# Layer 0's stage borders: first gathers moved into the block before, a wait for row stores moved to their reader, shared weights loaded in two parts

**Profile.** The page is one execution under the profiler, slowest core; times in us unless marked ns, Lnnn a source line. Parts: engine busy times, 40 slices in busy tenths (PEclk is TensorE's granted clock), DMA queues, the critical chain, the costliest instruction groups (busy, mean ns, idle before and its releaser), DMA issues. The chain is left out here.

```text
span 1808.1 us, 35172 instructions
## 1 busy us (share of the span) xinstructions
PE 1652.4 (91%) x11320; PEld 1006.2 (56%) x11323; DVE 1154.0 (64%) x1699; ACT 850.2 (47%) x1616; POOL 328.8 (18%) x526
## 2 busy tenths in 40 slices
PE   5897999999997999696999799999999999998988
PEld 5564666666665789543999344444444444444435
DVE  5762222222222577585665789999999899998863
ACT  3411222222222332343444177777777777776772
POOL 0002222222222343004630101111111111111100
PEclk9999999999998999798999599999999999999999
DMA  5621111111112121375743434444444444445524
GB/s 179 233 81 35 44 44 46 46 44 46 44 46 80 47 61 55 115 263 206 201 142 110 91 61 79 79 79 79 79 79 79 79 79 79 79 90 99 127 70 136
DMA packets 108621, 167.82 MB, mean 93 GB/s; under 512 B 23013, under 2 KB 72293, under 8 KB 108141
## 3 DMA queue, kind: packets, MB, share of 16 engines
q1 hardware_dynamic: 90588, 132.39, 28.5%
q0 software_dynamic: 10512, 28.72, 6.8%
q10 hardware_dynamic: 7424, 5.35, 0.9%
HBM read 119.45 MB, written 46.42 MB: 92 GB/s over the span
## 5 line engine op out<-in xcount | busy, mean ns | idle before, releaser
L1809 ACT ACTIVATE prob<-ps_attn 128x512 f32<-128x512 f32 x1024 | 556.0, 595 | 235.1 <-PE ps_attn L1735 162.3
L1839 DVE TENSOR_REDUCE top<-ps_attn 128x2 f32<-128x1024 f32 x512 | 601.1, 1219 | 65.2 <-PE ps_attn L1704 33.3
L1728 PE MATMUL ps_attn<-q_stack,k_stack 54*128 54x512 f32 (+3 forms) x1408 | 261.2, 412 | 42.7 <-ACT prob L1809 16.2
L1728 PEld LDWEIGHTS ps_attn<-q_stack,k_stack 54*128 54x128 f32 x1408 | 119.0, 186 | 309.8 <-ACT prob L1809 262.7
L1748 PE MATMUL ps_attn<-prob,v_stage 128*32 128x512 f32 x2048 | 276.0, 611 | 2.6 <-DVE o_stage L1889 2.6
L1704 PE MATMUL ps_attn<-k_stack,q_stack 52*128 52x512 f32 (+3 forms) x1408 | 217.2, 385 | 16.7 <-DVE top L1839 6.1
L1008 DVE TENSOR_TENSOR hidden<-silu,ps_routed 128x512 f32<-128x512 f32 x71 | 48.8, 687 | 210.8 <-PE ps_routed L929 210.8
L1704 PEld LDWEIGHTS ps_attn<-k_stack,q_stack 52*128 52x128 f32 x1408 | 130.4, 194 | 39.3 <-DVE top L1839 23.3
L929 PE MATMUL ps_routed<-wg,rows_t 128*128 x284 | 135.6, 600 | 0.9 <-ACT rows_t L972 0.5
L938 PE MATMUL ps_routed<-wd,hidden_t 128*128 x568 | 134.3, 379 | 1.0 <-DVE hidden_t L1013 1.0
L929 PE MATMUL ps_routed<-wu,rows_t 128*128 x284 | 133.4, 592 | 0.0
(11 more groups left out here) (287 smaller groups left out, 2453.6 us busy)
## 6 DMA issues: line engine op xcount, KB each, us to landing
k_stack<-k_dram SPq DMA_DIRECT2D x192, 128.0 KB
y_rows_dram<-y_rows SPq DMA_DIRECT2D x71, 128.0 KB, 1.7
xn_rows_dram<-xn_stage SPq DMA_DIRECT2D x64, 128.0 KB, 1.7
wi_raw<-in_wi SPq DMA_DIRECT2D x8, 1024.0 KB, 5.3
wo_raw<-in_wo SPq DMA_DIRECT2D x8, 1024.0 KB
q_dram<-qk_part SPq DMA_DIRECT2D x16, 512.0 KB, 3.5
k_dram<-qk_part SPq DMA_DIRECT2D x16, 512.0 KB, 3.5
q_stack<-q_dram SPq DMA_DIRECT2D x64, 128.0 KB
```

The source lines that it names most:

```text
L1728: last = T.matmul(ps[:, banks[h], a - half * 512:b - half * 512], ks[s][tile, side, kb * P:(kb + 1) * P].bitcast(F22), qs[s][tile, a:b].bi ...
L1809: nc.scalar.activation(prob[kb % 2][:, c, :], ps[:, SCORE_BANKS[u % 3], :], ACT.Exp, scale=UNIT[c % 2]).then_inc(exp_ready, 1)
L1839: V.reduce_max(top[:, half, :, qb], ps[:, 2 * half:2 * half + 2, :], AX.X).then_inc(s1_read, 1)
```

**Starting point.**

| what | us |
|---|---|
| time, median of 3 runs (lowest, highest) | 1819.23 (1813.68, 1820.24) |
| time of the profiled execution | 1809.93 |
| span of the profile | 1808.1 |
| PE busy over the span | 1652.4 (91%) |
| first block: last group of one-hot tiles made by DVE | 136.69 to 139.63 |
| first block: PE's output matmuls for the last group, first and second half | 136.49 to 138.43, 140.48 to 142.47 |
| PE idle ahead of its first work in the second block | 5.44 |
| PE idle ahead of its first work in the third block | 10.44 |
| routed block, PE busy of the 402.80 between 152.20 and 555.00 | 401.65 |
| shared block, PE busy of the 135.00 between 575.00 and 710.00 | 125.89 |

**Computes.**

```python
xn = _layernorm(x, axis=-1)
x = x + scan(xn, W_in, b_in, A_log, W_out, b_out) + ffn(xn, ...)

def ffn(x, Wg_s, Wu_s, Wd_s, Wg, Wu, Wd, Wr, rb):
    shared = expert(x, Wg_s, Wu_s, Wd_s)        # silu(x @ Wg.T) * (x @ Wu.T) @ Wd.T
    probs = sigmoid(einsum('bsh,eh->bse', x, Wr) + rb)
    scores, idx = top_k(probs, 2)
    cw = (one_hot(idx, 8) * scores[..., None]).sum(-2)
    out = shared
    for e in range(8):
        out = out + cw[..., e:e+1] * expert(x, Wg[e], Wu[e], Wd[e])
    return out
```

**Modification.**

1. The transfer targets of the gathers (`rows`, `row_tokens`) outlive the second block. POOL issues the first two gathers at the end of the first block, as soon as `token` is there. For that, PE places the last two groups of one-hot tiles before the last group's `out`, and DVE makes `token` before it adds the last two groups to X.
2. SP no longer waits for the last row stores at the end of the second block; POOL waits for them in the third block, ahead of its first gather.
3. The shared gate and up weights come in two transfers each (the first 128 columns, then the other 384), where there were four each of 128 columns; ACT cuts the first columns as soon as these have landed, where it waited for all columns of a matrix.
4. The first addition of the bias to X on POOL stands alone at the start of the second block; an unused tile is gone.

```diff
         @block.gpsimd
         def _(pool):
             nc.gpsimd.memset(b3[:], 0.0).then_inc(cleared, 1)
             nc.gpsimd.memset(w3[:], 0.0).then_inc(cleared, 1)
+            pool.wait_ge(token_ready, 1)
+            for s in range(XN):
+                pool.wait_ge(xn_stored[s], stored(NT // XN - 1))
+            for s in range(2):
+                weights["start"]["gather"](pool, s, s)
...
                 out(g)
-                place(g - 1)
-            place(GROUPS - 1)
-            nc.tensor.matmul(ps_table, const["ones"], zeros[:], start=False, stop=True).then_inc(table_done, 1)
+                if g < GROUPS - 1:
+                    place(g - 1)
+                if g == GROUPS - 2:
+                    place(GROUPS - 2)
+                    place(GROUPS - 1)
+                    nc.tensor.matmul(ps_table, const["ones"], zeros[:], start=False, stop=True).then_inc(table_done, 1)
...
                 if g + 2 < NC // W:
                     one_hots(g + 2)
-            dve.wait_ge(table_done, 1)
-            step(V.tensor_copy(T[:, 0:2 * NB], ps_table))
-            step(V.scalar_tensor_tensor(route["token"][:, 0:NB], table[:, 1, :], float(P), table[:, 0, :], ALU.mult, ALU.add))
+                if g == NC // W - 3:
+                    dve.wait_ge(table_done, 1)
+                    step(V.tensor_copy(T[:, 0:2 * NB], ps_table))
+                    step(V.scalar_tensor_tensor(route["token"][:, 0:NB], table[:, 1, :], float(P), table[:, 0, :], ALU.mult, ALU.add))
+                    dve.sem_inc(token_ready, 1)
...
-            for i in range(IC):
-                for name, sem in (("g", loaded[0]), ("u", loaded[1])):
-                    sp.dma_start(raw[name][:, :, columns(i)], w[name][:, :, columns(i)]).then_inc(sem, 16)
-            sp.dma_start(raw["d"][:], w["d"]).then_inc(loaded[2], 16)
+            for n, cols in enumerate((slice(0, P), slice(P, I0))):
+                for name in ("g", "u"):
+                    sp.dma_start(raw[name][:, :, cols], w[name][:, :, cols]).then_inc(loaded[name][n], 16)
+            sp.dma_start(raw["d"][:], w["d"]).then_inc(down_loaded, 16)
...
+            for sem, count in rows_stored:
+                pool.wait_ge(sem, count)
             by_twos(pool, GROUPS, gather)
...
-                for name, parts, sem in (("g", wg, loaded[0]), ("u", wu, loaded[1])):
-                    act.wait_ge(sem, 16 * IC)
+                for name, parts in (("g", wg), ("u", wu)):
+                    if i < 2:
+                        act.wait_ge(loaded[name][i], 16)
                     nc.scalar.copy(parts["high"][:, :, columns(i)], raw[name][:, :, columns(i)]).then_inc(w_high, 1)
...
+def routed_start(signals, m, route, xn_dram, nc):
+
+    ids = [m.sb(f"row_tokens{s}", [P, 1], I32) for s in range(2)]
+    xg = [m.sb(f"rows{s}", [P, D]) for s in range(2)]
+    ids_ready, gathers, gathered = signals.sem("ids_ready"), signals.sem("gathers"), signals.gather_sems("gathered", 2)
+
+    def gather(pool, i, s):
+        nc.gpsimd.tensor_copy(ids[s][:], route["token"][:, bass.ds(i, 1)]).then_inc(ids_ready, 1)
+        pool.wait_ge(ids_ready, i + 1)
+        pool.sem_inc(gathers, 1)
+        nc.gpsimd.indirect_dma_start(xg[s][:], None, xn_dram, bass.IndirectOffsetOnAxis(ap=ids[s][:, 0:1], axis=0)
+                                     ).then_inc(gathered[s], 16)
...
             store(BLOCKS0 - 1, 0, BLOCKS0 // 2)
-            sp.wait_ge(y_stored[0], stored(BLOCKS0 // 2))
-            sp.wait_ge(y_stored[1], stored(BLOCKS0 // 2 - 1))
...
-            with pool.Fori(0, NT) as j:
+            pool.wait_ge(bias_loaded, 16)
+            add_bias(0)
+            with pool.Fori(1, NT) as j:
                 for s in range(2):
                     gather(j * 2 + s, s, j)
-                pool.wait_ge(bias_loaded, 16)
-                nc.gpsimd.tensor_tensor(X[:, bass.ds(j, 1), :].rearrange("p o d -> p (o d)"), X[:, bass.ds(j, 1), :].rearrange("p o d -> p (o d)"),
-                                        bo[:], ALU.add)
+                add_bias(j)
```

More of the change, by code:

```diff
@@ L231, in norm_route_and_scan @@
         dest = m.sb(f"dest0", [P, NC])
-        keep = m.sb(f"keep0", [P, NC])
         row_i = m.sb(f"row_i0", [P, NC], I32)
@@ L245, in norm_route_and_scan @@
         first_tables, rest_tables = m.sem("first_tables_loaded"), m.sem("rest_tables_loaded")
-        totals_read, early_used = m.sem("totals_read"), m.sem("early_tiles_used")
+        totals_read, early_used, token_ready = m.sem("totals_read"), m.sem("early_tiles_used"), m.sem("token_ready0")
         wz = m.sb("w_z", [P, HC, D])
@@ L641, in _, with shared_expert @@
                     one_hots(g + 2)
-            dve.wait_ge(table_done, 1)
-            step(V.tensor_copy(T[:, 0:2 * NB], ps_table))
-            step(V.scalar_tensor_tensor(route["token"][:, 0:NB], table[:, 1, :], float(P), table[:, 0, :], ALU.mult, ALU.add))
-def shared_expert(nc, signals, X, xnT, w, route, y_dram, stats):
+                if g == NC // W - 3:
[3 more added lines that the diff above has]
+                    dve.sem_inc(token_ready, 1)
+def shared_expert(nc, signals, X, xnT, w, route, y_dram, stats, rows_stored):
     N = 512
@@ L668, in shared_expert @@
         first_added, back_added = m.sem("back_first_added"), m.sem("back_added")
-        loaded = m.sems("shared_w_loaded", 3)
+        loaded = {name: m.sems(f"shared_w{name}_loaded", 2) for name in ("g", "u")}
+        down_loaded = m.sem("shared_wd_loaded")
         w_high, w_low, x_high, x_low = m.sem("shared_w_high"), m.sem("shared_w_low"), m.sem("shared_x_high"), m.sem("shared_x_low")
@@ L765, in _ @@
             for i in range(IC):
-                for name, parts, sem in (("g", wg, loaded[0]), ("u", wu, loaded[1])):
-                    act.wait_ge(sem, 16 * IC)
+                for name, parts in (("g", wg), ("u", wu)):
+                    if i < 2:
+                        act.wait_ge(loaded[name][i], 16)
                     nc.scalar.copy(parts["high"][:, :, columns(i)], raw[name][:, :, columns(i)]).then_inc(w_high, 1)
-            act.wait_ge(loaded[2], 16)
+            act.wait_ge(down_loaded, 16)
             nc.scalar.copy(wd["high"][:], raw["d"][:]).then_inc(w_high, 1)
@@ L840, in _ @@
             software_pipelined(dve, GROUPS, gated, add)
+def routed_start(signals, m, route, xn_dram, nc):
[8 more added lines that the diff above has]
+                                     ).then_inc(gathered[s], 16)
+    return {"gather": gather, "rows": xg, "gathered": gathered}
 def routed_experts(nc, signals, X, w, route, xn_dram, y_dram, const):
@@ L849, in routed_experts @@
         wg, wu, wd, w_loaded = w["wg"], w["wu"], w["wd"], w["loaded"]
-        ids = [m.sb(f"row_tokens{s}", [P, 1], I32) for s in range(2)]
-        xg = [m.sb(f"rows{s}", [P, D]) for s in range(2)]
+        xg, gathered = w["start"]["rows"], w["start"]["gathered"]
         xt = [m.sb(f"rows_t{s}", [P, HC, P]) for s in range(2)]
@@ L856, in routed_experts @@
         yr = [m.sb(f"y_rows{s}", [P, D]) for s in range(2)]
-        ids_ready, gathers, gathered = m.sem("ids_ready"), m.sem("gathers"), m.gather_sems("gathered", 2)
         xt_done, xt_ready, g_done, u_done = m.sem("rt_xt_done"), m.sem("rt_xt_ready"), m.sem("rt_g_done"), m.sem("rt_u_done")
@@ L886, in gather, with add_bias @@
                 pool.wait_ge(xt_done, reusable(i))
[L887 to L891, removed]
-            with pool.Fori(0, NT) as j:
+                w["start"]["gather"](pool, i, s)
+            def add_bias(j):
+                nc.gpsimd.tensor_tensor(X[:, bass.ds(j, 1), :].rearrange("p o d -> p (o d)"), X[:, bass.ds(j, 1), :].rearrange("p o d -> p (o d)"),
+                                        bo[:], ALU.add)
+            pool.wait_ge(bias_loaded, 16)
+            add_bias(0)
+            with pool.Fori(1, NT) as j:
                 for s in range(2):
                     gather(j * 2 + s, s, j)
-                pool.wait_ge(bias_loaded, 16)
-                nc.gpsimd.tensor_tensor(X[:, bass.ds(j, 1), :].rearrange("p o d -> p (o d)"), X[:, bass.ds(j, 1), :].rearrange("p o d -> p (o d)"),
-                                        bo[:], ALU.add)
+                add_bias(j)
             by_twos(pool, BLOCKS0 - 1 - 2 * NT, gather, first=2 * NT)
@@ L1024, in _ @@
             turned(BLOCKS0 - 1, 0, 0)
+    return [(y_stored[0], stored(BLOCKS0 // 2)), (y_stored[1], stored(BLOCKS0 // 2 - 1))]
 RANK_AFTER = 7
@@ L2206, in program @@
                           "from": {n: by_expert(a[n]) for n in ("wg", "wu", "wd")}}
+                    ew["start"] = routed_start(signals, me, route, xn_dram, nc)
                     norm_route_and_scan(nc, signals, tiles(a["x"]), X, stats, xnT, xn_dram, chunks(a["wr0"]), const["rb0"], const, route, tables0,
@@ L2209, in program @@
                                         ew, experts)
-                    routed_experts(nc, signals, X, ew, route, xn_dram, y_dram, const)
```

(3 more changed lines are left out.)

**Predicted.** PE was taken to bound the routed and shared blocks almost alone, so earlier PE starts count. 3.2 + 1.2 + 5.0 - 0.3 = 9.1 us, from 1819.2 to 1810.1; predicted 1810 us, range 1804 to 1815.

**Effect.** Change in run time: -0.46%.

| | us |
|---|---|
| before, median of 9 runs (lowest, highest) | 1816.65 (1813.68, 1820.24) |
| after, median of 9 runs (lowest, highest) | 1809.44 (1804.11, 1812.84) |
| ratio after to before, 95% interval | 0.9954 (0.994 to 0.9967) |
| profiled executions: before, after | 1809.93, 1810.33 |

By the ratio the kernel became 0.46% faster, 8.4 us of 1816.65 (the medians alone differ by 7.2). The two profiled executions alone would say that nothing was won. So the traces are compared stage by stage here, and not span by span.

The account below looks back on a forecast made before the run.

Parts of the forecast that it names:

- where I had 4.4: First border, scan's block to routed experts: 3.2 us from an earlier PE start plus 1.2 us for the clock.
- where I had 4.7: Second border, before the shared expert's block: 5.0 us from an earlier PE start, less 0.3 us for late down weights.
- PE's start at 575.1: Second border: PE begins the shared block at about 575.1 and not 580.10, 5.0 us won.
- The 0.3 us that I charged for late down weights: Shared block: down weights land late and ACT takes them before its first silu, which may give back 0.3 us.
- the first border's 3.2 us: First border: earlier token table and gathers let PE begin the first expert at about 149.0, not 152.22; 3.2 us won.
- ends before the second rows land: First block: about 1.4 us longer, with last output matmuls and additions behind the table, but over before the second gather's rows land.
- four microseconds behind the second gather: First border: the first expert's matmuls begin four microseconds after the second gather's issue at about 144.9, so at about 149.0.
- the strongest way to a slower time: Block's end waits for POOL's gathers, last outputs run at lower clock, small loads land no sooner: near 1823; slower 0.04.
- The 1.2 us for a clock that stays up: First expert's matmuls: a shorter PE pause keeps the clock up, some 2 us at 60%, so 1.2 us.

**Why the prediction was right in its sum, and where it was wrong.**

I forecast 9.1 us less, and 8.4 were measured. By the traces the two borders contribute otherwise than I had them: the first (from the scan's block to the routed experts' block) 0.9 us where I had 4.4, the second (from there to the shared expert's block) 7.0, with what it brought inside that block, where I had 4.7. Two misses of opposite sign make the sum, so that it fits is in part luck. The 1810 also rests on a start of 1819.2, the median of three runs; over nine it is 1816.65.

**Main cause: the shared expert's block begins sooner.** PE stood still for 10.44 us ahead of it and now for 4.97. The trace splits that: 1.3 us because the block no longer waits for the last row store (1.14 us from the last row copy to the first load, where it was 2.48), and 4.3 because ACT's first cut waits only for the first 128 columns (2.20 us from the first load to the first cut, where it was 6.54). That it is the wait, and not the smaller number of transfers, shows in a kernel that still had the old loads: there too the first 128 gate columns landed 2.2 us after their issue, while ACT waited for all 512. Some 0.2 us of the gain go back, since from the first cut to PE's first matmul it is now 1.59 us, where it was 1.39: ACT waits 0.17 us for the up columns. I had put PE's start at 575.1; it was 574.78. From the last row copy to PE's first matmul it took 4.9 us in every trace with the store wait moved and the shared weights loaded in two parts (5.3 in a variant with one gather moved back), and 10.4 and 11.0 in the two without.

**The 0.3 us that I charged for late down weights were not paid.** All shared weights came in five transfers where there had been nine, ACT cut the down weights at 578.49 without a wait, and its first silu at 580.38 was in time for PE.

**A gain that I did not see: 1.1 us inside the shared block.** From the first to the last gate matmul it took 128.8 us before and 127.7 after, and the same pair shows in all the other traces (128.9 without the second border's parts, 127.5 to 127.7 with them). PE works at the lower clock twice here: from its start in the block, and once more around the second group, ahead of which it waits 4.01 us for DVE to cut the next rows, before and after alike. At a granted clock of 0.50 its busy time was 5.60 and 4.85 us before (580.1 to 585.7 and 596.1 to 602.8) and 5.10 and 3.20 after (574.8 to 579.9 and 593.8 to 597.0). A pair of matmuls took 0.86 us from start to start at that level and 0.47 at the full clock, so the 2.2 us less of slow work are worth about 1.0 us, an estimate from these rows.

**The step that failed: the first border's 3.2 us.** POOL's first two gathers now stand inside the first block, ahead of the border. The token table and the gathers came within 0.4 us of where I had put them. I wrote that the longer first block "ends before the second rows land", and put the experts' matmuls four microseconds behind the second gather, as before; they came 6.08 behind it (145.24 to 151.32). DVE's last addition did end ahead of the landing, at 146.65. But the block's end waits for the landing itself. POOL left the block only at 148.1, 0.1 us after the second gather had landed, and the next block began at 148.36. In the five traces of kernels that issue gathers inside the first block, POOL left it 0.1 us after the last landing, and the next block began 3.09 to 3.12 us after the second gather's issue (3.19 after the only one, where a single gather stood there). That held whether DVE's last addition had ended 0.4 or 2.5 us before the next block began, and whether or not POOL had another 0.96 us of work behind the gather. So what was moved ahead of the border came back as a longer border. I had named this wait, together with last outputs at the lower clock, as the strongest way to a slower time, but it stood in no term of the sum. The Trainium skill, "DMA: Bandwidth & Descriptors", section "Anatomy of one DMA — SWDGE (gpsimd) path", gives a transfer issued from POOL about 2 us and its bytes on top; an estimate by that fit is 2.3 us for the 128 KB of one gather. This trace has a median of 2.7 from issue to landing, and it decides. What is left of the 3.2 us is 0.9, with the clock's part in it: from PE's last projection in the first block to DVE's first gating in the second it took 25.6 us before (25.6 and 26.1 in two more traces without this part) and 25.4, 24.5 and 24.8 in three with it.

**The 1.2 us for a clock that stays up failed too.** PE's pause ahead of its first work in the second block went from 5.44 us to 3.42, but the granted clock was down at 0.50 (1.2 GHz) all the same from 150 to 156. The four gate matmuls took 3.78 us (3.71 before), and the four up matmuls behind them 2.81 (1.88 before). The moved table also made a new pause of 2.54 us for PE in the first block, ahead of the last group of one-hot tiles; in the profiled execution of after the clock fell there as well, and the sixteen last output matmuls took 4.69 us. When the same kernel was traced again they took 3.85, after the same pause of 2.54.

**What stays open: how the gain is shared out.** Timed alone, with only the store wait moved and the shared weights in two parts, the kernel took 0.9976 and 0.998 of before, 4.4 and 3.6 us less; with only the gathers moved ahead 0.9993 (0.9977 to 1.0008), 1.3 us. The whole: 0.9954 and 0.9956. The traces add up to 0.9 us at the first border and 7.0 at the second with the shared block, less some 0.4 ahead of layer 1's first matmuls: 7.5 us, inside both intervals of the whole. Where layer 1's attention starts, the kernel with the second border's parts alone was 5.3 and 4.4 us ahead of before in two traces, near its timed gain, and the whole change 4.9 and 7.6. My sum of 4.4 for the first border fits the timed distance between the whole and these parts, but no trace shows it there, and single traces vary too much to say where else it would be.

**What to carry to other kernels.**

Before you move a gather ahead of a stage's end, see whether the stage's end waits for it: count from its issue to the first instruction of the next stage. Where it doesn't land ahead of the last other work, as here, expect little: 0.9 us of 3.2. A stage that begins with loads can gain from a small first load with a wait of its own; here 128 columns of 512 took the wait from 6.54 us to 2.20. And where one stage varies by 4 us on its own, compare the traces stage by stage, and don't read a gain of 8 us from two spans.

**What the runs showed of the hardware that I had not expected.**

A block's end waits for a gather that POOL issued in it, as told above, but not for a store of SP's: in after the last row store was issued at 570.25 and took 1.7 us to land, while the next block's first load was issued at 570.99.

The lower clock doesn't follow from the length of a pause alone. The timeline of PE in before, at the second group of the shared block:

```profile
597.95 1.22 PE L699 MATMUL ps_shared<-x_shared_high,wg_shared_high 128*128 128x512 f32 x2 [4.01 <-DVE x_shared_low L788]
598.96 1.05 PE L699 MATMUL ps_shared<-x_shared_low,wg_shared_high 128*128 128x512 f32 x2
599.82 1.05 PE L699 MATMUL ps_shared<-x_shared_high,wg_shared_low 128*128 128x512 f32 x2
```

and the same place in after:

```profile
592.38 0.72 PE L709 MATMUL ps_shared<-x_shared_high,wg_shared_high 128*128 128x512 f32 x2 [4.01 <-DVE x_shared_low L801]
592.94 0.63 PE L709 MATMUL ps_shared<-x_shared_low,wg_shared_high 128*128 128x512 f32 x2
593.41 0.82 PE L709 MATMUL ps_shared<-x_shared_high,wg_shared_low 128*128 128x512 f32 x2
594.03 1.05 PE L709 MATMUL ps_shared<-x_shared_high,wu_shared_high 128*128 128x512 f32 x2
```

The pause is 4.01 us in both, after the same work. Before, the pairs take 1.05 us or more from the start; after, 0.63 and then, with PE already at work again, 1.05. Two executions of one program differ at one and the same pause too. In the first block of after PE pauses for 2.54 us and then runs these rows:

```profile
140.00 1.13 PE L386 MATMUL ps_route<-hot_block_no,hot_row 128*128 128x142 bf16 x8 [2.54 <-DVE hot_block_no L626]
...
141.04 4.69 PE L377 MATMUL ps_route<-w_out,gelu_z 128*128 128x256 f32 x16
```

The same place when after was traced again:

```profile
139.71 0.68 PE L386 MATMUL ps_route<-hot_block_no,hot_row 128*128 128x142 bf16 x8 [2.54 <-DVE hot_block_no L626]
...
140.29 3.85 PE L377 MATMUL ps_route<-w_out,gelu_z 128*128 128x256 f32 x16
```

The view of stretches shows the clock of after there (columns: stretch and length, then busy time of PE, PEld, DVE, ACT and POOL, the granted clock, DMA share and GB/s):

```profile
138.00:144.00 6.00, 4.00 (x18) 3.54 (x19) 4.11 (x10) 0.00 (x0) 1.10 (x2) 0.72 0.00 0
144.00:148.00 4.00, 1.73 (x9) 1.17 (x7) 1.75 (x4) 0.00 (x0) 1.36 (x3) 1.00 0.23 66
148.00:156.00 8.00, 5.75 (x10) 2.60 (x11) 0.00 (x0) 2.63 (x4) 3.00 (x5) 0.62 0.12 35
```

The clock, whose two levels are 1.2 and 2.4 GHz (0.50 and 1.00), is 0.72 in the mean of the first stretch. With the first border's parts alone the sixteen output matmuls behind a pause of 2.53 us took 3.85 us too. The third stretch holds the first expert's matmuls at the lower clock.
